# Layer-norm roots of a node batch on GpSimd instead of VectorE, and the node stage's PSUM banks shared differently

**Trace summary.** The page is one execution under the profiler, slowest core; times in us unless marked ns, Lnnn a source line. Parts: engine busy times, 40 slices in busy tenths (PEclk is TensorE's granted clock), DMA queues, the critical chain, the costliest instruction groups (busy, mean ns, idle before and its releaser), DMA issues. The chain is left out here.

```text
span 9984.5 us, 99178 instructions
## 1 busy us (share of the span) xinstructions
PE 5351.8 (54%) x27211; PEld 4069.7 (41%) x27211; DVE 3893.3 (39%) x12006; ACT 2994.9 (30%) x6214; POOL 4698.0 (47%) x5466
## 2 busy tenths in 40 slices
PE   0122112211011587787777588787888887765220
PEld 0122112211011466666666366565665665543220
DVE  7311111111911355554544244454454553332229
ACT  1011111111510255555556233233332332111006
POOL 0376777777977322222221662432323213334779
PEclk9955555555555688888888688888888887777655
DMA  0433433322922222222222343333333333222239
GB/s 22 155 112 108 115 110 111 101 64 71 286 69 65 90 97 96 95 95 94 96 93 77 83 117 94 95 102 84 96 95 92 93 91 88 73 76 62 64 84 277
DMA packets 571556, 996.31 MB, mean 100 GB/s; under 512 B 103123, under 2 KB 277346, under 8 KB 571136
## 3 DMA queue, kind: packets, MB, share of 16 engines
q1 hardware_dynamic: 451712, 745.28, 24.5%
q0 software_dynamic: 119424, 245.90, 9.3%
HBM read 534.17 MB, written 456.62 MB: 99 GB/s over the span
## 5 line engine op out<-in xcount | busy, mean ns | idle before, releaser
L1766 POOL DMA_INDIRECT att_rows<-rows,redirect x784 | 761.5, 971 | 1050.9 <-PE att_t L1881 846.9
L1377 POOL TENSOR_SCALAR dense_first_norm<-dense_first_mv 125x4 f32<-125x4 f32 x100 | 52.9, 529 | 1395.0 <-DVE dense_first_mv L1435 1395.0
L1476 DVE TENSOR_TENSOR dense_u_sb<-dense_y_sb,dense_rb_ps 128x500 f32<-128x500 f32 x400 | 269.3, 673 | 983.8 <-PE dense_rb_ps L1265 983.8
L1256 PEld LDWEIGHTS dense_st_ps<-mean_col,dense_sq 128*125 128x125 f32 x3200 | 420.8, 194 | 310.9 <-issue 259.4
L1265 PE MATMUL dense_rb_ps<-ident,dense_rstd 125*128 125x125 f32 x3200 | 537.8, 321 | 1.2 <-DVE dense_u_sb L1476 1.2
L1265 PEld LDWEIGHTS dense_rb_ps<-ident,dense_rstd 125*128 125x128 f32 x3200 | 489.9, 228 | 85.3 <-issue 85.1
L1324 ACT ACTIVATE dense_u_sb<-dense_u_sb,dense_gb 128x500 f32<-128x500 f32 x400 | 321.5, 804 | 561.7 <-DVE dense_u_sb L1476 561.7
L2112 DVE TENSOR_TENSOR att_message<-att_v_ps,att_at 128x512 f32<-128x512 f32 x245 | 168.8, 689 | 674.1 <-PE att_v_ps L1871 669.3
L1256 PE MATMUL dense_st_ps<-mean_col,dense_sq 128*125 128x1 f32 x3200 | 386.5, 242 | 76.8 <-DVE dense_v L1036 76.8
L707 PE MATMUL fturned<-ident,frows 128*128 128x128 f32 x196 | 54.6, 434 | 694.5 <-DMA frows<-h,fsource_rows 694.5
L1815 PE MATMUL att_small<-heads,att_query 128*128 128x4 f32 x1960 | 310.1, 281 | 184.7 <-DVE att_v L1036 66.7
(11 more groups left out here) (428 smaller groups left out, 16017.9 us busy)
## 6 DMA issues: line engine op xcount, KB each, us to landing
rows<-dense_out_rows SPq DMA_DIRECT2D x400, 250.0 KB
att_seg<-seg_rows SPq DMA_DIRECT2D x245, 256.0 KB, 4.0
rows<-att_out_rows SPq DMA_DIRECT2D x196, 256.0 KB, 2.3
att_cross<-cross_row SPq DMA_DIRECT2D x196, 256.0 KB
att_cont<-cont_row SPq DMA_DIRECT2D x245, 128.0 KB, 3.1
agg_d<-bzero SPq DMA_DIRECT2D x50, 515.6 KB
dense_agg_in<-agg_d SPq DMA_DIRECT2D x100, 257.8 KB
rows<-dense_first_rows SPq DMA_DIRECT2D x100, 257.8 KB
```

Source lines behind the costliest of these rows:

```text
L1256: t = nc.tensor.matmul(st_ps[0:NP, i * 4 + j:i * 4 + j + 1], sq[:, n % 2, j * NP:j * NP + NP], g.mean_col[:, 0:1], start=True, stop=True)
L1476: nc.vector.tensor_tensor(u_sb[:, n % 3, :], y_sb[:, n % YR, :], rb_ps[:, 0:CHUNK], ALU.mult).then_inc(scaled, 1)
L1766: nc.gpsimd.indirect_dma_start(out=rows[:, n % 2, u, :], out_offset=None, in_=table, in_offset=bass.IndirectOffsetOnAxis(ap=source[:, t:t ...
```

**Starting point.**

- median of three runs: 10009.26 us
- the profiled execution's own time, and its span: 9986.56 us, 9984.5 us
- node stage in the span: about 3250 us to 5500 us
- in it, of 3800 us to 4100 us: TensorE, VectorE, ScalarE, GpSimd busy: 239.13, 155.06, 162.97, 78.69 us
- granted TensorE clock there: 0.84 of full
- periods of four steps from 3500 us to 4600 us: 48
- ScalarE's two operations on `y_ps`, mean: 674 and 680 ns
- ScalarE's Gelu of a step, its copy to `out_rows`, its last Gelu, mean: 804, 582, 677 ns
- VectorE's scale, and its sum for an entering chunk, mean: 673, 683 ns
- VectorE's bn_stats, bn_aggr (four each a chunk), mean: 281, 157 ns
- TensorE, pieces of `rb_ps` and `st_ps` (eight each a step), mean: 323, 243 ns
- VectorE's 13 small operations of a batch, mean: 164 to 202 ns

**Computes.**

```python
res = x
h = _conv(x, src, dst, ...)                     # for such a node: x @ Ws[0] + bs[0]
h = gelu(_layernorm(h, ln_g[0], ln_b[0])) + res
for i in range(1, 4):
    res = h
    h = _conv(h, src, dst, ...)                 # h @ Ws[i] + bs[i]
    h = gelu(_layernorm(h, ln_g[i], ln_b[i])) + res
h = _conv(h, src, dst, ...)
return gelu(h)                                  # x + this is layer-normed once more
```

**Change tried.** The steps of a batch's roots are divided: VectorE only reads `st_ps` and adds epsilon (`variances`), one step earlier than the whole root was taken before, and GpSimd raises the 125 by 20 tile to the power -1/2 (`root`), ahead of `first` in its step. `last_product` writes `t_ps`, the bank of `turn`, and no longer `last_ps`; it waits for `z_ready` instead of `last_ready`. `last_turn` keeps `last_ps` and takes over the wait for `last_ready`. `turn` and `copy_turned` come three steps after `first` instead of two. The stages after it keep Newton's steps.

```diff
+def read_variances(nc, var_read, st, v):
     nc.vector.tensor_scalar(v, st, EPS, None, ALU.add).then_inc(var_read, 1)
...
+TURN = 3
...
+            def root(b):
+                pool.wait_ge(var_read, b + 1)
+                after(pool, rb_ready, BATCH * (b - 1))
+                nc.gpsimd.tensor_tensor(rstd[:, b % 2, :], v[:, b % 2, :], minus_half[:, :], ALU.pow
+                                        ).then_inc(rstd_ready, 1)
             for n in STEPS:
+                if (b := batch_at(n)) is not None:
+                    root(b)
                 if (k := first_at(n)) is not None:
                     first(k)
...
-            def root(b):
+            def variances(b):
                 dve.wait_ge(stats_ready, BATCH * (b + 1))
-                after(dve, rb_ready, BATCH * (b - 1))
-                newton(nc, dve, link, var_read, rstd_ready, b + 1, st_ps[0:NP, :], rstd[:, b % 2, :], v[:, :],
-                       hv[:, :], bits[:, :], tmp[:, :])
+                after(dve, rstd_ready, b - 1)
+                read_variances(nc, var_read, st_ps[0:NP, :], v[:, b % 2, :])
...
             for n in STEPS:
-                b, r = divmod(n - BATCH - 1, BATCH)
-                if r == 0 and 0 <= b < NSEQ // BATCH:
-                    root(b)
                 if is_step(n - LQ):
                     scale(n - LQ)
+                if (b := batch_at(n)) is not None:
+                    variances(b)
...
-            def turn(k):
+            def turn(n, k):
                 pe.wait_ge(first_ready, k + 1)
                 after(pe, x2_ready, k)
+                after(pe, z_ready, lasts_before(n))
...
-            def last_product(k):
-                after(pe, last_ready, k)
+            def last_product(n, k):
+                after(pe, z_ready, k)
+                after(pe, x2_ready, turns_before(n))
                 pe.wait_ge(h_ready, k // SLOTS * SETS + (CONVS - 1) * SLOTS + k % SLOTS + 1)
-                nc.tensor.matmul(last_ps[:, 0:CHUNK], w_sb[:, LAYERS - 1, :], xb_of(k), start=True, stop=True
+                nc.tensor.matmul(t_ps[:, 0:CHUNK], w_sb[:, LAYERS - 1, :], xb_of(k), start=True, stop=True
                                  ).then_inc(pre_ready, 1)
             def last_turn(k):
                 pe.wait_ge(sum_ready, k + 1)
+                after(pe, last_ready, k)
...
-                if (k := first_at(n - 2)) is not None:
-                    turn(k)
+                if (k := first_at(n - TURN)) is not None:
+                    turn(n, k)
```

More of the change, by code:

```diff
@@ L1030, in _, with newton @@
                 ins.then_inc(seg_ready, 1)
-def newton(nc, dve, link, var_read, root_ready, count, st, rstd, v, hv, bits, tmp):
+def read_variances(nc, var_read, st, v):
     nc.vector.tensor_scalar(v, st, EPS, None, ALU.add).then_inc(var_read, 1)
+def newton(nc, dve, link, var_read, root_ready, count, rstd, v, hv, bits, tmp):
     dve.wait_ge(var_read, count)
@@ L1095, in dense_chain @@
         mean = sb("mean", [D, CONVS])
[L1096 to L1099, removed]
+        v = sb("v", [NP, 2, 4 * BATCH])
         rstd = sb("rstd", [NP, 2, 4 * BATCH])
@@ L1104, in dense_chain @@
         last_mv = sb("last_mv", [NP, 2, 4, 2])
-        minus_half = sb("minus_half", [NP, 4])
+        minus_half = sb("minus_half", [NP, 4 * BATCH])
         first_norm = sb("first_norm", [NP, 4, 4])
@@ L1176, in last_at, with batch_at, lasts_before, turns_before @@
             return k if r == 0 and 0 <= k < NCH else None
+        def batch_at(n):
+            b, r = divmod(n - BATCH, BATCH)
+            return b if r == 0 and 0 <= b < NSEQ // BATCH else None
+        def lasts_before(n):
+            return min(max(-(-(n - SETS - 2) // CONVS), 0), NCH)
+        def turns_before(n):
+            return min(max((n - TURN + SETS) // CONVS + 1, 0), NCH)
         def rows_of(table, c):
@@ L1297, in _ @@
                     measure(n - 1)
-                if (k := first_at(n - 2)) is not None:
-                    turn(k)
+                if (k := first_at(n - TURN)) is not None:
+                    turn(n, k)
                 if (k := last_at(n)) is not None:
-                    last_product(k)
+                    last_product(n, k)
                 if is_step(n - LQ):
@@ L1335, in last_gelu @@
                 after(act, last_turned_ready, k - 1)
-                nc.scalar.activation(z_sb[:, k % 2, :], last_ps[:, 0:CHUNK], ACT.Gelu,
+                nc.scalar.activation(z_sb[:, k % 2, :], t_ps[:, 0:CHUNK], ACT.Gelu,
                                      bias=b_sb[:, LAYERS - 1:LAYERS]).then_inc(z_ready, 1)
@@ L1378, in norm @@
                 link(nc.gpsimd.tensor_scalar(out[:, 0, :], mv[:, :, 1], EPS, None, ALU.add))
-                link(nc.gpsimd.tensor_tensor(out[:, 1, :], out[:, 0, :], minus_half[:, :], ALU.pow))
+                link(nc.gpsimd.tensor_tensor(out[:, 1, :], out[:, 0, :], minus_half[:, 0:4], ALU.pow))
                 return nc.gpsimd.tensor_tensor(out[:, 3, :], out[:, 2, :], out[:, 1, :], ALU.mult)
@@ L1425, in _ @@
             nc.vector.memset(first_rows[:, :, :, D:ROWS_W], 0.0)
-            nc.vector.memset(v[:, :], 0.0).then_inc(weights_ready, 1)
+            nc.vector.memset(v[:, :, :], 0.0).then_inc(weights_ready, 1)
             dve.wait_ge(bias_ready, 1)
@@ L2079, in _ @@
                     after(dve, rb_ready, LN_B * (b - 1))
-                    newton(nc, dve, link, var_read, root_ready, b + 1, st_ps[:, :], rstd[:, b % 2, :], v[:, :],
-                           hv[:, :], bits[:, :], tmp[:, :])
+                    read_variances(nc, var_read, st_ps[:, :], v[:, :])
+                    newton(nc, dve, link, var_read, root_ready, b + 1, rstd[:, b % 2, :], v[:, :], hv[:, :],
+                           bits[:, :], tmp[:, :])
                 if (s := due(n, 0)) is not None:
```

**Predicted.** A loop of waits through VectorE, GpSimd, ScalarE and TensorE was taken to set the node stage's pace. Gains of 340 us and 30 us, less about 10 us for collisions, gave 9650 us, range 9500 to 9850.

**After the run.** Run time went down by 1.5%.

| | before | changed |
|---|---|---|
| median | 10012.14 us (9999.42 to 10068.33, 4 runs) | 9872.98 us (9859.19 to 9883.49, 4 runs) |
| ratio to before | | 0.9846, 95% interval 0.9812 to 0.988 |
| span of the profiled execution | 9984.5 us | 9881.8 us |

The change takes 139 us off, where some 360 us were forecast. It is outside the predicted range (9500 to 9850 us), on the slow side of it.

What follows compares the result with a forecast made beforehand.

Steps and rivals of the forecast that it cites:

- that the kernel gets faster: Whole kernel: 9650 us predicted, with a chance of 0.88 of being faster by over 1%.
- how the loop closes: Node stage: the loop now closes through ScalarE, which still stands for GpSimd's last root, 3.7 us a period.
- some collisions: Node stage: about 10 us taken off the 370 us gain; a batch's power meeting an entering chunk costs some 2.5 us.
- the period before: Node stage before the change: 48 periods of four steps in 1100 us, 22.9 us each.
- the loop's length after: Node stage with both chunks: 18.1 us summed, 18.5 with semaphores; 78 periods gain 4.4 us each, 340 us.
- variance and spread 2.2: TensorE's term in the summed loop, after ScalarE's last copy and squares and before the scale: 2.2 us.
- the ends of the stage: Node stage, the 22 periods without both chunks: perhaps 1.5 us gained in each, 30 us.
- a slow power: GpSimd's batch power takes 10 us or more, delaying spreads and entering chunks: about 10050 us; slower by over 1%: 0.04.
- VectorE's relief: Node stage: about 2.5 us of Newton's steps leave VectorE's queue.

**Why the prediction was wrong: the loop was found, and its length missed.**

**The main cause.** The change took TensorE's stops away, but not the loop behind them: GpSimd takes the root of the leaving chunk only after all its work on the entering one, ScalarE stands for it in its own order, and the squares that TensorE needs lie behind that. With the banks changed a period takes 21.1 us, where it took 21.8 before. What shows it is the run that only turned GpSimd's order round, so that the leaving chunk's root comes first: 9505.66 us against the changed kernel's 9872.98, with 16.6 us a period, and with that stand of ScalarE gone. The bank change alone could not shorten what still ran through GpSimd and ScalarE.

**Right: that the kernel gets faster, and how the loop closes.** The prediction said that the loop would then close through ScalarE, standing for GpSimd's last root, and forecast 370 us less some collisions. The stand is there, 242.6 us in 51 times between 3500 us and 4600 us. But what the loop costs was missed.

**Wrong, first: the period before.** The prediction divided 1100 us by 48, the count of a wait, which the table of before calls the count of periods, and had 22.9 us. Some periods leave no such wait. The leaving norms themselves lie 21.8 us apart (1700.9 us over 78 periods). That is 1.1 us too much in each of 78 periods, 86 us of gain that was never to be had.

**Wrong, second and largest: the loop's length after.** 18.1 us were summed, 18.5 with semaphores; 21.06 us were measured, so 78 x 2.56 = 200 us are missing. In a period with no power operation ahead of the entering chunk, 21.28 us from measurement to measurement, the parts are:

| part | summed | measured |
|---|---|---|
| GpSimd, entering and leaving chunk | 6.2 | 6.77 |
| from the leaving norm to VectorE's scale | 9.0 | 11.83 |
| scale, variance, next measurement | 2.9 | 2.68 |

The miss of 2.8 us is in the middle part. The sum went down ScalarE's queue to the second squares behind its stand, and took TensorE to be free and at its usual pace when they came. ScalarE was even quicker than summed: 6.0 us from the start of its normalization to the end of those squares (3915.34), for 6.8. But TensorE had already stopped at the first squares, at 3908.58, and stood 3.93 us. It then had to do everything between in its order: a measurement, the turn, a spread, the copies out, the leaving chunk's turn, and only then the product, measurement and spread that VectorE waits for. ScalarE's first squares ended at 3912.46 and TensorE's spread at 3921.10, 8.6 us later.

Half of the clock made that queue long. In the 5.8 us behind the stand the granted clock was 0.51, the 1.2 GHz level, after 1.00 ahead of it; the five groups took 5.82 us to the start of the next product, and the same five at the full level 3.02 us in the run with the order turned. That is 2.8 us, as much as the whole miss of this part. An estimate from these rows: at the full level the path through TensorE's queue would be 11.83 - 2.80 = 9.0 us, no more than was summed. So the term that failed is that of TensorE, "variance and spread 2.2": its queue came in place of ScalarE's as the longer one, and it ran at half the clock.

No run holds the clock up, but the changed kernel's own trace tells its periods apart by it. From 3700 us to 4600 us each of 43 stands of 3.4 to 5.1 us is followed by the same five groups, which take 4.2 to 6.0 us, as the granted clock comes back earlier or later:

| five groups behind the stand | granted clock in them | period, no power ahead of the entering chunk | period, power ahead of it |
|---|---|---|---|
| 4.2 to 4.8 us | 0.64 to 0.73 | 19.6 to 20.2 us (6) | 21.4 us (2) |
| 5.5 to 6.0 us | 0.50 to 0.55 | 20.4 to 21.6 us (28) | 22.2 to 22.7 us (7) |

The prediction had seen this effect ahead of the change (a last product of 2.04 us, about twice its pace elsewhere) and counted nothing for it afterwards; it moved to the new stop. The Trainium skill, "TensorE: Matmul & The Clock Gate", section "HAM oscillation — how this bites in real kernels", tells of the same pattern, of a stop that leaves the work after it at the lower clock, paid again each time round; the trace agrees, with 0.51 granted behind the stand of 3.93 us.

**Wrong, third, the other way: the ends of the stage.** 30 us were forecast for the 22 periods with only one of the two chunks; 70 us were measured (31 ahead, 39 behind), and no run tells more of them. For the middle, the first two errors give 340 - 86 - 200 = 54 us, where 58 were measured.

**The rival: a slow power.** The prediction gave an estimate of 4 to 5 us for the batch's power on 20 columns, and over 10 us as the way to the slower side. It took 3735 ns in the mean. With a subtraction in its place, which leaves the batches' roots out, the kernel took 9816.9 us, 56 us less, so the power held the loop only where it met it. The prediction had named these meetings, 20 of some 2.5 us each, but took off only 10 us for all collisions; the 200 us above contain them. In the trace from 3700 us to 4600 us the power stands ahead of the entering chunk in 9 of 43 periods and holds it up by 2.1 to 2.2 us. These periods are 21.4 to 22.7 us long, the others 19.6 to 21.6.

VectorE's relief, 2.5 us of Newton's steps a batch, bought nothing on balance: with Newton's steps back on VectorE and all else as changed the kernel took 9873.93 us. With the bank change, its waits and the later turn undone, and the power and the earlier read kept, it took 10000.28 us, so the gain of the change is nearly all theirs.

**What to carry to other kernels.**

When a stop is taken from one engine, draw the loop again in every engine's own order: an engine that is then held by the next stop brings its whole queue with it, and not only the instruction that is waited for. Ask first whether two pieces of work on the engine at the head of the loop stand in the wrong order; here the leaving chunk was ready 3.7 us before the entering one and was served after it, and serving it first was worth 367 us, against 139 us for banks and roots. Take a period from the distance of two starts of the same instruction, never from the count of a wait, which not every period leaves. And do not price TensorE's work behind a stand at its full pace: here the same five groups took 4.2 to 6.0 us behind the stands, and 3.0 us where none was ahead of them.

**What the runs showed of the hardware.**

The power operation of GpSimd took 1037 ns for 4 columns on 125 partitions and 3.53 us for 20 at its quickest. An estimate from these two: about 0.16 us a column and 0.4 us beside ((3.53 - 1.04) / 16).

The same power on 125 by 4 took either 1.04 or 1.60 us for entering chunks. In the changed kernel's timeline the slow one began 0.04 us before a VectorE sum of two operands in SBUF, and the quick one below ran beside none:

```profile
3903.56 1.60 POOL L1396 TENSOR_TENSOR dense_first_norm<-dense_first_norm,dense_minus_half 125x4 f32<-125x4 f32 x1
...
3903.60 0.68 DVE L1508 TENSOR_TENSOR dense_xb<-dense_xb,dense_u_sb 128x500 f32<-128x500 f32 x1
...
3926.57 1.04 POOL L1396 TENSOR_TENSOR dense_first_norm<-dense_first_norm,dense_minus_half 125x4 f32<-125x4 f32 x1
```

The Trainium skill, "GPSIMD Engine Reference", section "Specifications", says that GpSimd shares its SBUF interfaces with VectorE and that they contend when a VectorE instruction has two inputs in SBUF. The trace agrees in part. Of the 200 powers on 4 columns in it 30 were slow, and each of the 30 ran beside such a sum that began 0.03 to 0.04 us after it; none of the 128 without one was slow. But 42 of the quick ones ran beside such a sum too, 20 of them with the same start. So the sum alone does not decide; no run took it away, and what else it takes stays open.

How long TensorE stood did not alone decide on the clock behind it either. In the run with GpSimd's order turned a measurement of eight pieces took 1.03 us behind a stand of 2.50 us (granted clock 1.00 in the 3.1 us from its start), and 1.84 us behind one of 2.40 us (0.50 in 3.0 us):

```profile
3911.28 1.03 PE L1271 MATMUL dense_st_ps<-mean_col,dense_sq 128*125 128x1 f32 x8 [2.50 <-ACT dense_sq L1335]
...
3927.77 1.84 PE L1271 MATMUL dense_st_ps<-mean_col,dense_sq 128*125 128x1 f32 x8 [2.40 <-ACT dense_sq L1335]
```
